# A byte mask turned into 8-bit floats and back: VectorE word operations in place of ScalarE conversions

## The edit

The bytes 0/1 are viewed as 32-bit words, four bytes each. To hide, VectorE shifts a word left by 6 and takes the exclusive-or with 0x40404040, so that a byte 0 becomes 0x40 (the 8-bit float 2.0) and a byte 1 becomes 0; `HIDE` is changed to match. To show, the two steps are undone in reverse order. One operation covers four tiles, 128x512 words. All sixteen hiding operations are now VectorE's, one behind every fourth block of layer 0 from block 5 on; the sixteen showing operations are VectorE's too, four after each group of the first of the later products. ScalarE does none of them.

```diff
-    HIDE = 2.0 ** 21
+    HIDE = -2.0 ** 20
+    TWO = 0x40404040
...
+        adj_words = adj[:, :, :, :].bitcast(I32)
...
-        def hide_act(act, g):
-
-            act.wait_ge(p_ready, (g + 1) * NT)
-            for c in range(4):
-                t = slice(4 * c, 4 * c + 4)
-                act.activation(hidden[:, g, t, :], adj[:, g, t, :], ACT.Copy, bias=-1.0,
-                               saturate=False).then_inc(hidden_ready, 1)
-
-        def show_act(act, g):
-
-            for c in range(4):
-                t = slice(4 * c, 4 * c + 4)
-                act.activation(adj[:, g, t, :], hidden[:, g, t, :], ACT.Copy, bias=1.0).then_inc(adj_back, 1)
...
             for g in range(NG):
-                show_act(act, g)
-            for g in range(NG):
                 next_inputs_act(act, 1, g)
...
                 elu_act(act, g, g)
-                if g < NG - 1:
-                    hide_act(act, g)
             layer1_act(act)
...
-        BESIDE_LAST = {1: "elu0", 2: "elu1", 3: "hide0, elu2", 4: "elu3", 5: "norm0", 7: "norm1, hide1",
-                       9: "norm2", 10: "unit, max1, max2", 11: "hide2, max3", 12: "keys",
-                       13: "max4, max5, hide3, max6, max7"}
+        BESIDE_LAST = {1: "elu0", 2: "elu1", 3: "elu2", 4: "elu3", 5: "norm0", 7: "norm1",
+                       9: "norm2", 10: "unit, max1, max2", 11: "max3", 12: "keys",
+                       13: "max4, max5, max6, max7"}
...
-        def hide_dve(dve, c):
-
-            t = slice(4 * c, 4 * c + 4)
-            dve.tensor_scalar(hidden[:, NG - 1, t, :], adj[:, NG - 1, t, :], -1.0, None, ALU.add,
-                              saturate=False).then_inc(hidden_last, 1)
+        def hide_dve(dve, g, c):
+
+            words = adj_words[:, g, 4 * c:4 * c + 4, :]
+            dve.wait_ge(p_ready, g * NT + 4 * c + 4)
+            dve.tensor_scalar(words, words, 6, TWO, ALU.logical_shift_left, ALU.bitwise_xor).then_inc(hidden_ready, 1)
+
+        def show_dve(dve, g):
+
+            for c in range(4):
+                words = adj_words[:, g, 4 * c:4 * c + 4, :]
+                dve.tensor_scalar(words, words, TWO, 6, ALU.bitwise_xor, ALU.logical_shift_right).then_inc(adj_back, 1)
 
         def blocks_dve(dve, first, groups):
 
             for n in range(first, (len(groups) + 2) * NT):
                 if n < len(groups) * NT:
                     block_dve(dve, *groups[n // NT], n % NT)
+                if first == 0 and n % GT == 1 and GT <= n < NG * NT + GT:
+                    hide_dve(dve, *divmod(n // GT - 1, NT // GT))
                 for k, (al, g) in enumerate(groups):
...
                     product_dve(dve, n, g)
+                    if n == 1:
+                        show_dve(dve, g)
...
             if half == 1 and jt % GT == 0:
-                pe.wait_ge(hidden_last, jt // GT + 1)
+                pe.wait_ge(hidden_ready, 4 * (NG - 1) + jt // GT + 1)
```

More of the change, by code:

```diff
@@ L31 @@
 U8 = mybir.dt.uint8
+I32 = mybir.dt.int32
 AX_X = mybir.AxisListType.X
@@ L213, in graph_layers @@
         hidden_ready = sem("hidden_ready")
-        hidden_last = sem("hidden_last")
         adj_back = sem("adj_back")
@@ L661, in group_step_dve @@
                     layer_norm_dve(dve, LAYER[al], g, step)
-                if what.startswith("hide"):
-                    hide_dve(dve, step)
                 if what.startswith("max"):
```

## The computation

```python
def gat(h, adj, W, a):            # layers 0, 2, 3; slopes 0.2, 0.2, 0.01
    Wh = h @ W
    e = leaky_relu((Wh @ a_src)[:, None] + (Wh @ a_dst)[None, :])
    att = softmax(where(adj > 0, e, -9e15), axis=1)
    return elu(att @ Wh)

def taylor(h, adj, w_k, w_q):     # layer 1
    h = h - h.mean(-1, keepdims=True)
    h = h / max(norm(h), 1e-12)
    att = softmax((h @ w_k) @ (h @ w_q).T / sqrt(8))
    a = adj * att
    a = a / a.sum(-1, keepdims=True)
    return (a + a @ a / 2 + (a @ a) @ (a @ a) / 6) @ h

for layer in (gat0, taylor, gat2, gat3):
    x = layernorm(x + layer(x, adj))
```

## Where the time went without the edit

| | |
|---|---|
| Median of 3 runs | 432.67 us (432.32 to 432.83) |
| Span of the profiled execution | 433.5 us |
| PE (matmul) busy | 407.6 us, 94% |
| DVE (VectorE) busy | 301.4 us, 70% |
| ACT (ScalarE) busy | 181.0 us, 42% |
| POOL (GpSimd) busy | 67.1 us, 15% |

### One profiled run, no edit

The page is one execution under the profiler, slowest core; times in us unless marked ns, Lnnn a source line. Parts: engine busy times, 40 slices in busy tenths (PEclk is TensorE's granted clock), DMA queues, the critical chain, the costliest instruction groups (busy, mean ns, idle before and its releaser), DMA issues.

```text
span 433.5 us, 7489 instructions
## 1 busy us (share of the span) xinstructions
PE 407.6 (94%) x3043; PEld 234.9 (54%) x3043; DVE 301.4 (70%) x709; ACT 181.0 (42%) x217; POOL 67.1 (15%) x104
## 2 busy tenths in 40 slices
PE   8999999978996999998999999999999999899992
PEld 6623344334343677777999999884333333333330
DVE  2296999868587899995323223566698887699993
ACT  3140754756683988889980000222203113211001
POOL 8000366761000000000000001111010110101111
PEclk9669999979897999999999999999999999999998
DMA  8999000000000000000000000000000000000000
GB/s 123 107 107 107 4 0 2 1 1 2 0 0 2 0 2 2 2 2 2 3 2 3 2 3 2 3 2 0 0 2 0 0 0 2 0 1 12 14 0 24
DMA packets 3137, 5.82 MB, mean 13 GB/s; under 512 B 352, under 2 KB 928, under 8 KB 3104
## 3 DMA queue, kind: packets, MB, share of 16 engines
q0 software_dynamic: 2304, 4.20, 9.7%
q1 hardware_dynamic: 800, 1.15, 0.8%
HBM read 17.41 MB, written 0.52 MB: 41 GB/s over the span
## 4 chain that ended last, share of the span: by engine, by line
issue 73%; PE 20%; POOL 5%; DVE 1%; POOLq 0%; ACT 0%; DVEq 0%; ACTq 0%
PE psum L944 13%; POOL rstd L335 2%; PE psum L901 2%; POOL v L333 2%; PE psum L890 1%; PE psum L880 1%; PE psum L1106 1%; PE psum L909 1%; POOL rstd L267 0%; DVE x L615 0%; PE psum L1114 0%; POOL kq_part L290 0%; PE psum L928 0%; POOL h_scaled L276 0%; POOL k_stack L300 0%
## 5 line engine op out<-in xcount | busy, mean ns | idle before, releaser
L944 PE MATMUL psum<-prob,val 128*65 128x512 f32 x384 | 172.4, 601 | 0.4 <-DVE prob L560 0.4
L560 DVE SCALAR_TENSOR_TENSOR prob<-r_row,b_col,adj 128x512 f32<-128x512 f32 x192 | 135.0, 748 | 0.0
L944 PEld LDWEIGHTS psum<-prob,val 128*65 128x65 f32 x384 | 51.5, 139 | 106.8 <-issue 77.3
L1086 PEld LDWEIGHTS psum<-val,prob 128*128 128x128 f16 x1536 | 86.3, 97 | 3.5 <-issue 2.3
L1086 PE MATMUL psum<-val,prob 128*128 128x128 f16 x1536 | 87.2, 218 | 1.0 <-DVE e L707 1.0
L1097 PE MATMUL psum<-adj,hide 128*128 128x512 fp8e4 x128 | 52.4, 410 | 2.7 <-ACT r_row L408 1.6
L333 POOL TENSOR_TENSOR v<-mv,powers 128x4 f32<-128x4 f32 x12 | 6.6, 546 | 307.9 <-DVE mv L597 307.9
L341 ACT ACTIVATE xT<-psum 64x512 f32<-64x512 f32 x16 | 9.1, 589 | 105.3 <-PE psum L880 105.3
L1098 PE MATMUL psum<-r_row 72*128 72x512 bf16 (+1 forms) x128 | 52.4, 410 | 0.0
L709 DVE TENSOR_REDUCE e<-psum 128x256 f32<-128x512 f32 x12 | 8.3, 691 | 47.2 <-PE psum L1086 47.2
L1024 PEld LDWEIGHTS psum<-val,prob 128*128 128x128 f16 x512 | 31.0, 97 | 8.9 <-issue 2.2
(11 more groups left out here) (120 smaller groups left out, 363.6 us busy)
## 6 DMA issues: line engine op xcount, KB each, us to landing
adj<-adj_t POOLq DMA_DIRECT2D x16, 256.0 KB, 21.0
x<-x_rows SPq DMA_DIRECT2D x1, 512.0 KB, 3.6
out_rows<-x SPq DMA_DIRECT2D x4, 128.0 KB, 1.7
wts<-weights SPq DMA_DIRECT2D x1, 101.5 KB, 5.5
```

The source lines that it names most:

```text
L560: dve.scalar_tensor_tensor(out=prob[:, g, jt, :], in0=r_row[:, g, :], scalar=b_col[:, al % 2, jt:jt + 1], in1=adj[:, g, jt, :], op0=ALU.ma ...
L944: last = pe.matmul(psum[0:FV, k % 2, :], val[:, SLOT[al], jt, :], prob[:, g, jt, :], start=(jt == 0), stop=(jt == NT - 1))
L1086: last = pe.matmul(product_sums(k, q), prob16[:, g, jt, a, q * PART:(q + 1) * PART], val16[:, (n + 1) % 2, jt, 0:HALF], start=(q == 0 and ...
```

## Expected

VectorE's back-to-back blocks, with TensorE just behind, were taken to bound layer 0. Layer 0 +2.2 us, row maxima -1.3 us and way back zero gave +0.9 us, 433.6 us; predicted 433.5 us, range 431.3 to 435.2.

## On the chip

New time over old: 1.0038, so close to no change.

The changed kernel takes 435.66 us as the median of 20 runs (434.61 to 437.82), the kernel before 433.68 us (432.04 to 435.75, 20 runs). The ratio is 1.0038, with a 95% interval of 1.0023 to 1.0053: slower by 1.65 us, 1.0 to 2.3; the medians differ by 1.98 us. Both kernels scatter by 3 to 4 us. The spans of the kernel before, in a second set of 24 runs, lie on three levels: 429.8 to 430.1 us in 4 runs, 430.5 to 432.0 in 12, 433.0 to 433.5 in 8; those of the changed kernel lie at 432.8 to 434.2 us in 18 of 20. The one after, 433.2 us, is an ordinary one. So the two spans can't be compared as they stand, and the stages have to be compared one by one.

What follows compares the result with a forecast made beforehand.

Steps and rivals of the forecast that it cites:

- the first term: Layer 0's weighted mask: word operations between VectorE's blocks make layer 0 end about 2.2 us later.
- The second term: Stretch of row maxima: four old VectorE operations of 1.22 us go away, a gain of 1.3 us.
- ScalarE's conversions bought nothing by leaving: Layer 0: ScalarE's conversions of 1.89 us run beside the mask and nobody waits for them, so moving twelve buys nothing.
- a word operation would take 0.42 us: VectorE: 0.42 us for 512 elements, estimated from conversions of 2048 and 1024 elements at 1.22 and 0.69 us.
- VectorE's blocks are what TensorE runs into: Layer 0's mask: VectorE is busy back to back, TensorE just behind, only about 0.1 us spare at the last block.
- Three operations: Layer 0: three of ten word operations stand where VectorE already waits 0.34 us for GpSimd's power, so cost nothing.
- The other seven: Layer 0 before the last block: seven word operations remain, 0.34 us each start to start, 2.4 us.
- the 0.2 us taken off for spare time and unevenness: Layer 0: 2.4 us less the spare 0.1 us and a little unevenness gives about 2.2 us.
- The third: Row maxima: the old VectorE operation at 99.97 stands on the chain; its removal gives back 1.1 us.
- the fourth: Row maxima: the last of the four old VectorE operations fits into the same wait for copies.
- The way back: From 197 us on: sixteen operations leave ScalarE for VectorE, two thirds idle there; nobody waits before 280 us: zero.
- The way to a faster kernel that was named: TensorE's gap at 106 to 109 us shrinks, its clock stays up, layer 0 absorbs half: about 431.2 us; faster 0.25.

## Review

### Why the prediction was right in its direction and wrong in its size

The main cause of the measured outcome is this: ten 32-bit-word operations of 0.42 us were put between VectorE's weight blocks in layer 0, where VectorE has no time to spare, and they delay TensorE there by 3.17 us (43.37 us before, 46.54 us after, from TensorE's first transpose of finished sums to the end of layer 0's sums). With these operations behind the last block the stage took 43.38 us and the kernel 431.98 us, 0.9956 of the time before; with all sixteen hiding operations done twice it took 49.29 us and the kernel 438.96 us.

The prediction added +2.2 us for layer 0 and -1.3 us for the row maxima, +0.9 us in all. The step that failed is the first term, the added work in layer 0: it was sized at 2.2 us and measured 3.17 us. The second term was too large by 0.3 us. The runs give +3.2 - 1.0 = +2.2 us, and the whole kernel +1.65 us (1.0 to 2.3) by the ratio, +1.98 us by the medians.

- That ScalarE's conversions bought nothing by leaving was right. ScalarE lost 51 us of busy time, and no stage shows it: the attention takes 66.64 us and the rest 233.37 us in both kernels.
- That a word operation would take 0.42 us, by the slope between conversions of 1024 and 2048 elements, was right: the medians are 420 and 418 ns, and where GpSimd is idle the next operation is pushed by 0.33 us. The Trainium skill, "VectorE: DVE Perf Modes", section "Mode 2×_2P", says that an operation with one tensor source in SBUF makes two elements a cycle even at 32 bits; shift and exclusive-or follow it here, as 512 words in 0.42 us stand against 0.74 us for a 512-element block with two tensor sources.
- That VectorE's blocks are what TensorE runs into, with 0.1 us to spare at the last one, was right, and was the step that gave the sign. The loss shows in groups 2 and 3, 1.58 us each; in group 1 TensorE's train of matmuls is as long as before, 12.02 us. At the last block VectorE is 3.16 us later and TensorE ends its sums 3.17 us later, so nothing of the spare time softened the blow.
- The term of layer 0 was mis-sized in three places. Three operations stand where VectorE waits 0.34 us for a power that GpSimd computes for the normalisation, and were taken as free; they cost 0.15, 0.17 and 0.13 us, because the power itself takes 1.61 us beside such an operation, where it took 1.46. With the operations moved away from there it took 1.46 to 1.48 us again. The other seven were forecast at 0.34 us each, 2.4 us together, and cost 2.7 us: only one, at 45.45 us, pushed its neighbour by 0.33 us, and two that stood beside a running cast of GpSimd took 0.61 us and pushed it by 0.53. And the 0.2 us taken off for spare time and unevenness did not come.
- The gain in the row maxima was forecast at 1.3 us and is about 1.0 us (45.37 us with the old hiding conversions and only the way back changed, 44.38 without them, neither trace with a second fall of the clock). That this came near is partly luck, as its account was wrong. Four VectorE conversions of 1.22 us went away behind layer 0. Without the first two VectorE has its rows normalised 1.34 us earlier (8.92 us behind the end of layer 0's sums, where it was 10.26), but TensorE, busy with scores at half clock, transposes them only 0.05 us earlier (11.49 us against 11.54 with the old conversions). The third was named as the one on the chain, and the fourth as lying in a wait for ScalarE's copies. By the traces it is the other way round: VectorE is 0.56 us ahead in front of the fourth and 1.05 us behind it, and most of the third's length is lost in those waits.
- The way back, from floats to bytes, was forecast at zero and is zero by the stages: with it alone on VectorE layer 0 and the rest took 43.39 and 233.37 us. Its time alone, 434.35 us and a ratio of 0.9993 to 1.0040, would not prove it.
- The absolute time, 435.66 us, lies above the range of 431.3 to 435.2 for a second reason. The forecast set out from three runs with a median of 432.67 us, and over 20 runs the kernel before has 433.68 us, 1.0 us more, with single runs from 432.04 to 435.75. On the three runs' median the measured difference of 1.98 us would have given 434.65 us.
- The way to a faster kernel that was named, a clock that no longer falls at 106 to 109 us, was seen in the profiled execution: the kernel before has eight matmuls 0.43 us apart there, the changed one has none. That is why the two profiled spans, 433.5 and 433.2 us, are almost equal. But a kernel with only the way back changed, which keeps the old hiding conversions, has none either, so the traces do not show it as an effect of the change. Its profiled span is 431.2 us; the changed kernel's lies 2.0 us above it, as the medians do. Whether the fall has become rarer is open.

### What to carry to other kernels

Two engines with almost equal periods leave no slack that a busy share of 70% over the whole kernel would show. Before work is moved to an engine, compare when it delivers and when its consumer needs it at the tightest point of each period; work that is 4.5 times cheaper there (0.42 us against 1.89) still costs its whole length, while nobody had waited for the engine that it left. Then look for the place where the receiving engine waits and nobody needs it soon. Ten operations moved from between the blocks to behind the last one cost nothing that the kernel's time shows, where they had cost 3.2 us. They did hold up GpSimd by 3.7 us and the next normalisation by 1.1 us, which was free only because TensorE had other work. A short wait for another engine is no such place if the two engines slow each other: three operations put into waits of 0.34 us cost some 0.15 us each.

### What the runs showed of the hardware

- Shift and exclusive-or in one VectorE operation on 128x512 words, in place, took 0.42 us, a third of the 1.22 us of the conversion of the same bytes; a row of eleven took 3.77 us (0.34 us from start to start).
- A VectorE operation with one source took 0.61 us instead of 0.42 when a GpSimd cast was running as it started, and 0.87 us as the second of a pair. The other way round, GpSimd's power took 2.02 us beside a VectorE conversion and 1.04 us without it, and a GpSimd operation of 1.29 us took 4.98 us beside a row of eleven such VectorE operations.
- TensorE's clock fell from 2.4 to 1.2 GHz for 3.4 us (108.6 to 112.0) after gaps of 0.95 and 0.59 us in one profiled execution, and did not in another kernel with the same conversions. Over 24 runs of the kernel before, the span went from 429.8 to 433.5 us, and not in step with the mean granted clock: 429.8 to 430.1 us came at 0.961, 430.5 to 432.0 at 0.953 to 0.958, seven runs at 433.0 to 433.3 at 0.973 to 0.980.
